# Two attentions and a state-space stage in a decoder kernel: value sums packed into one 128-column result, scores issued in pairs, operations of the state-space stage merged and part of its sums moved to GpSimd

**Profile.** How to read it: one execution, slowest core, us unless ns; L and a number is a source line. 1 busy time by engine, 2 the same in 40 slices (tenths; PEclk the granted TensorE clock), 3 DMA queues, 4 the chain that set the end, 5 groups by cost and what they waited for, 6 DMA issues and landing times. The chain is left out here.

```text
span 874.1 us, 12468 instructions; the slowest of 8 cores (862.8 to 874.1 us)
## 1 busy us (share of the span) xinstructions
PE 686.1 (78%) x3924; PEld 470.5 (54%) x3924; DVE 579.7 (66%) x1146; ACT 422.0 (48%) x1241; POOL 367.1 (42%) x354
## 2 busy tenths in 40 slices
PE   4899999552889657769688696967676899897896
PEld 1466677441456434447465464745553567673564
DVE  3445255456578704998898989888965445756786
ACT  2344355220555445666575655656312455643652
POOL 4224330212334325675674857576503334302343
PEclk9599699756899966979797897979785589997998
DMA  7730000100000005506051450606000000000000
GB/s 195 192 110 1 1 1 2 30 0 0 1 2 1 11 15 193 192 4 194 10 185 40 155 168 27 195 2 192 1 0 16 1 1 1 1 1 1 1 14 13
DMA packets 19903, 47.43 MB, mean 54 GB/s; under 512 B 6032, under 2 KB 8931, under 8 KB 19070
## 3 DMA queue, kind: packets, MB, share of 16 engines
q1 hardware_dynamic: 19838, 46.64, 17.5%
HBM read 45.85 MB, written 0.79 MB: 53 GB/s over the span
## 5 line engine op out<-in xcount | busy, mean ns | idle before, releaser
L2020 POOL TENSOR_TENSOR ss_push<-ss_b_all,ss_drive 128x512 f32<-128x512 f32 x128 | 163.1, 1298 | 50.9 <-DVE ss_state_ps L1889 26.1
L1581 PE MATMUL ss_y_ps<-ss_part,w_first_ident 128*128 128x256 f32 x512 | 144.7, 425 | 26.3 <-DVE ss_part L1898 26.1
L1889 DVE TENSOR_TENSOR_SCAN ss_state_ps<-ss_decay_ps,ss_push 128x512 f32<-128x512 f32 x112 | 137.6, 1229 | 16.7 <-ACT ss_decay_ps L1757 5.0
L1581 PEld LDWEIGHTS ss_y_ps<-ss_part,w_first_ident 128*128 128x128 f32 x512 | 103.3, 211 | 57.3 <-DVE ss_part L1898 39.5
L1757 ACT ACTIVATE ss_decay_ps<-ss_delta,ss_neg_a 128x254 f32<-128x254 f32 x224 | 95.6, 469 | 66.0 <-DVE ss_state_ps L1889 65.9
L1898 DVE TENSOR_TENSOR ss_part<-ss_state_ps,ss_c_all 128x512 f32<-128x512 f32 x128 | 86.7, 677 | 19.8 <-PE ss_y_ps L1581 19.8
L450 ACT ACTIVATE ca_probs<-ca_scores,ca_neg_max 128x128 f32<-128x128 f32 x128 | 45.6, 375 | 54.3 <-DVE ca_neg_max L517 54.2
L525 DVE COPY ca_probsT<-ca_pT 128x512 f32<-128x512 f32 x32 | 22.1, 691 | 68.6 <-PE ca_pT L358 68.6
L450 ACT ACTIVATE xa_probs<-xa_scores,xa_neg_max 128x77 f32<-128x77 f32 x128 | 40.2, 336 | 28.1 <-DVE xa_neg_max L517 28.1
L525 DVE COPY xa_probsT<-xa_pT 77x512 f32<-77x512 f32 x32 | 21.9, 685 | 44.9 <-PE xa_pT L358 44.8
L1335 POOL TENSOR_TENSOR em_hid_low<-em_hid,em_hid_high 128x512 f16<-128x512 f32 x24 | 27.7, 1158 | 52.6 <-ACT em_hid_high L1098 52.1
(11 more groups left out here) (419 smaller groups left out, 1751.4 us busy)
## 6 DMA issues: line engine op xcount, KB each, us to landing
ss_b_all<-bc_dram SPq DMA_DIRECT2D x32, 512.0 KB, 9.8
ss_c_all<-bc_dram SPq DMA_DIRECT2D x32, 512.0 KB, 10.1
w_moe_d_gate<-d_gate SPq DMA_DIRECT2D x1, 1024.0 KB
w_moe_d_up<-d_up SPq DMA_DIRECT2D x1, 1024.0 KB
w_moe_d_down<-d_down SPq DMA_DIRECT2D x1, 1024.0 KB
w_moe_e_gate<-e_gate SPq DMA_DIRECT2D x1, 1024.0 KB, 8.1
w_moe_e_up<-e_up SPq DMA_DIRECT2D x1, 1024.0 KB, 11.0
w_moe_e_down<-e_down SPq DMA_DIRECT2D x1, 1024.0 KB, 12.1
```

The source lines that it names most:

```text
L1581: last = nc.tensor.matmul(y_ps[:, h, 0:N], const["ident"][:], part[:, u % PARTS, i, :], start=False, stop=u == UNITS - 1 and i == CH - 1)
L1889: nc.vector.tensor_tensor_scan(flat(state_ps[:, n % SLOTS]), flat(decay_at(g, u)), flat(push[:, n % PUSHES]), 0.0, ALU.mult, ALU.add).then ...
L2020: nc.gpsimd.tensor_tensor(push[:, n % PUSHES], b_all[:, slot, CH * c:CH * c + CH], drive[:, slot, h, :].unsqueeze(1).to_broadcast([128, CH ...
```

**Old kernel.**

| what | value |
|---|---|
| time, median of 3 runs | 875.54 us (872.61 to 886.18) |
| profiled execution | 875.94 us, span of its slowest core 874.1 us |
| spans of the 8 cores | 862.8 to 874.1 us |
| granted TensorE clock, both dies | 0.853 and 0.851 |
| busy over the span | PE 78%, PEld 54%, DVE 66%, ACT 48%, POOL 42% |

**Reference program.**

```python
# attention (causal with ALiBi; the cross attention has no bias and 77 keys)
q = (einsum('bld,ed->ble', x, Wq) + bq).reshape(b, l, 16, 8).transpose(0, 2, 1, 3)   # k, v alike
scores = einsum('bhqd,bhkd->bhqk', q, k) / sqrt(8) + alibi_causal
attn = softmax(scores, axis=-1)
out = einsum('bhqk,bhkd->bhqd', attn, v).transpose(0, 2, 1, 3).reshape(b, l, d)
return einsum('bld,ed->ble', out, Wo) + bo
...
# Mamba block: 256 channels, 16 states
delta = softplus(x_dbl[..., :64] @ dt_w.T + dt_b)
def step(h, ins):
    d_t, B_t, C_t, u_t = ins
    h = h * exp(d_t[:, :, None] * A) + (d_t * u_t)[:, :, None] * B_t[:, None, :]
    return h, einsum('bds,bs->bd', h, C_t)
y = (scan(step) + xm * D_ssm) * silu(res)
return y @ out_w.T + out_b
...
x = layernorm(x + causal_attention(x)); x = layernorm(x + masked_attention_ffn(x, ctx)); x = layernorm(x + moe(x))
x = layernorm(x + mamba_layer(x));      x = layernorm(x + cross_attention(x, ctx));      x = layernorm(x + grouped_moe(x))
```

**Patch.** In both attentions the values get a packed layout, so that four matmuls that accumulate leave all 16 heads of a sequence in 128 columns; for each part of four heads the matmuls of four column groups stand beside each other. Reciprocals, normalisation and output projection shrink to 128 columns with it, and the bias of v is folded into the output bias. Scores are made for two units at a time, alternating between their row groups, with one causal mask matmul of 512 columns per unit in place of four of 128. VectorE takes the maxima one step ahead, and the transposed probabilities have eight buffers in place of two. In the state-space stage VectorE scans twice and then makes one product of 1024 columns, GpSimd makes one `push` of 1024 columns and adds the two states of each even unit (`fold`), so TensorE has one matmul for that unit in place of two; halves of 256 columns in softplus, gates and deltas are merged to 512; the scaling of x goes from VectorE to ScalarE.

```diff
-    SCORES = 3
+    SCORES = 4
+    LAST = UNITS * NG
+    LATER = 12
+    TURNED = 8
...
-        v = s.sb("v", [kn, 2, G, H, Q])
+        v = s.sb("v", [kn, 2, G, 4, HG * (Q + HD)])
         probs = s.sb("probs", [128, 2, 4, kn])
-        probsT = s.sb("probsT", [kn, 2, 4 * T])
+        probsT = s.sb("probsT", [kn, TURNED, 4 * T])
...
-        wide = s.sb("wide", [128, HG, 4, Q])
-        scale = s.sb("scale", [128, HG * T])
-        oT = s.sb("oT", [128, HG * T])
+        out_bias = s.sb("out_bias", [1, D])
+        wide = s.sb("wide", [128, H, HD])
+        scale = s.sb("scale", [128, T])
+        oT = s.sb("oT", [128, T])
...
-                            nc.tensor.matmul(dst, const["ones_row"][0:1, 0:kn], w["bv"][0:1, :], start=True, stop=False)
-                            last = nc.tensor.matmul(dst, src, w["wv"][:], start=False, stop=True)
+                            last = nc.tensor.matmul(dst, src, w["wv"][:], start=True, stop=True)
                     last.then_inc(proj_ready, 1)
...
+                def score_pair(n):
...
-                    after(pe, exped, n - SCORES + 1)
+                    after(pe, exped, n - SCORES + 2)
+                    if causal:
+                        for m in (n, n + 1):
+                            nc.tensor.matmul(scores[:, m % SCORES, :].rearrange("p (h k) -> p h k", h=HG), const["ident16"][:],
+                                             const["causal16"][:].unsqueeze(1).to_broadcast([128, HG, kn]), start=True, stop=False)
                     for hg in range(HG):
-                        dst = scores[:, n % SCORES, kn * hg:kn * hg + kn]
-                        if causal:
-                            nc.tensor.matmul(dst, const["ident16"][:], const["causal16"][:], start=True, stop=False)
-                        last = nc.tensor.matmul(dst, q[Q * j:Q * j + rows, slot, hg, T * b:T * b + T],
-                                                k[Q * j:Q * j + rows, slot, hg, b, :], start=not causal, stop=True)
+                        for m in (n, n + 1):
+                            j = m % 4
+                            last = nc.tensor.matmul(scores[:, m % SCORES, kn * hg:kn * hg + kn], q[Q * j:Q * j + rows, slot, hg, T * b:T * b + T],
+                                                    k[Q * j:Q * j + rows, slot, hg, b, :], start=not causal, stop=hg == HG - 1 or not causal)
                     last.then_inc(scored, 1)
...
-                def weigh_values(g, slot, u):
-                    b, j, n = u // 4, u % 4, UNITS * g + u
-                    pe.wait_ge(copied, n + 1)
-                    if j == 0:
-                        after(pe, normed, G * g + b - 1)
-                    for hg in range(HG):
-                        last = nc.tensor.matmul(sums[Q * j:Q * j + Q, b % 2, T * hg:T * hg + T], v[:, slot, b, 4 * j + hg, :],
-                                                probsT[:, u % 2, T * hg:T * hg + T], start=True, stop=True)
-                    last.then_inc(summed, 1)
+                def weigh_values(at, hg):
+                    g, b = at // G, at % G
+                    if hg == 0:
+                        pe.wait_ge(copied, 4 * at + 4)
+                        after(pe, resid, at - 1)
+                    for j in range(4):
+                        n = 4 * at + j
+                        last = nc.tensor.matmul(sums[Q * j:Q * j + Q, at % 2, 0:T], v[:, g % 2, b, j, Q * hg:Q * hg + Q],
+                                                probsT[:, n % TURNED, T * hg:T * hg + T], start=hg == 0, stop=hg == HG - 1)
+                    if hg == HG - 1:
+                        last.then_inc(summed, 1)
                 def turn_inverses(at):
                     pe.wait_ge(widened, at + 1)
-                    after(pe, resid, at)
-                    for hg in range(HG):
-                        last = nc.tensor.matmul(scale_ps[:, T * hg:T * hg + T], wide[:, hg].rearrange("p j i -> p (j i)"), const["ident"][:],
-                                                start=True, stop=True)
-                    last.then_inc(scaled, 1)
+                    nc.tensor.transpose(sums[:, at % 2, T:2 * T], wide[:].rearrange("p h e -> p (h e)"), const["ident"][:]).then_inc(scaled, 1)
                 def project_out(at):
                     pe.wait_ge(normed, at + 1)
-                    dst = scale_ps[:, 0:D]
-                    nc.tensor.matmul(dst, const["ones_row"][0:1, 0:T], w["bo"][0:1, :], start=True, stop=False)
-                    for hg in range(HG):
-                        last = nc.tensor.matmul(dst, oT[:, T * hg:T * hg + T], w["wo"][:, hg, :], start=False, stop=hg == HG - 1)
-                    last.then_inc(y_done, 1)
...
+                def step(t):
+                    g, u = t // UNITS, t % UNITS
+                    if 0 <= t - 1 < LAST:
+                        turn(t - 1)
+                    if t % 2 == 0 and t + 2 < LAST:
+                        score_pair(t + 2)
+                    if 0 <= t - 5 < LAST:
+                        weigh_values((t - 5) // 4, (t - 5) % 4)
+                        if (t - 5) % 4 == 3:
+                            turn_inverses((t - 5) // 4)
+                    if g + 1 < NG and u in at_step:
+                        project(g + 1, (g + 1) % 2, at_step[u])
+                    if t % 4 == 3 and 11 <= t < LAST + 11:
+                        project_out(t // 4 - 2)
...
+                nc.tensor.matmul(scores[0:1, SCORES - 1, 0:D], w["bv"][:], w["wo"][:], start=True, stop=True).then_inc(out_bias_ps, 1)
...
-                def maxima(g, u):
-                    n = UNITS * g + u
-                    dve.wait_ge(scored, n + 1)
+                def maxima(n):
+                    dve.wait_ge(scored, n // 2 + 1)
                     after(dve, exped, n - SCORES + 1)
                     nc.vector.tensor_reduce(neg_max[:, n % SCORES], scores[:, n % SCORES, 0:4 * kn].rearrange("p (h k) -> p h k", h=4),
                                             AX.X, ALU.max, negate=True).then_inc(maxed, 1)
...
                 def normalise(at, slot):
-                    dve.wait_ge(summed, 4 * at + 4)
+                    dve.wait_ge(summed, at + 1)
                     dve.wait_ge(scale_ok, at + 1)
                     after(dve, y_done, at)
-                    nc.vector.tensor_tensor(oT[:], sums[:, slot, :], scale[:], ALU.mult).then_inc(normed, 1)
+                    nc.vector.tensor_tensor(oT[:], sums[:, slot, 0:T], scale[:], ALU.mult).then_inc(normed, 1)
                 def add_x(at, b):
                     dve.wait_ge(y_done, at + 1)
-                    nc.vector.tensor_tensor(r[:, b:b + 1, :], scale_ps[:, 0:D].unsqueeze(1), x[:, seq_range(at, 1), :], ALU.add).then_inc(resid, 1)
...
+                def step(t):
+                    g, u = t // UNITS, t % UNITS
+                    if t + 1 < LAST:
+                        maxima(t + 1)
+                    if 0 <= t - 1 < LAST:
+                        copy_turned(t - 1)
+                    if g + 1 < NG and u - 1 in at_step:
+                        evict_k(g + 1, (g + 1) % 2, at_step[u - 1])
+                    if t % 4 == 1 and 5 <= t < LAST + 5:
+                        invert(t // 4 - 1)
+                    if t % 4 == 2 and 10 <= t < LAST + 10:
+                        normalise(t // 4 - 2, t // 4 % 2)
+                    if t % 4 == 0 and 12 <= t < LAST + 12:
+                        if x_loaded is not None and t == 12:
+                            dve.wait_ge(x_loaded, 16)
+                        add_x(t // 4 - 3, (t // 4 - 3) % G)
...
+    FOLDED, FOLD_BEHIND = tuple(range(0, UNITS, 2)), 6
...
-                    pe.wait_ge(weighted, n + 1)
-                    for i in range(CH):
-                        last = nc.tensor.matmul(y_ps[:, h, 0:N], const["ident"][:], part[:, u % PARTS, i, :], start=False,
-                                                stop=u == UNITS - 1 and i == CH - 1)
+                    if u in FOLDED:
+                        pe.wait_ge(part_folded, folds(g, u))
+                        last = nc.tensor.matmul(y_ps[:, h, 0:N], const["ident"][:], folded_part[:, (folds(g, u) - 1) % 2, :], start=False, stop=False)
+                    else:
+                        pe.wait_ge(weighted, n // 2 + 1)
+                        for i in range(CH):
+                            last = nc.tensor.matmul(y_ps[:, h, 0:N], const["ident"][:], part[:, u % PARTS, i, :], start=False,
+                                                    stop=u == UNITS - 1 and i == CH - 1)
                     last.then_inc(summed, 1)
...
+                def scale_x(g):
+                    act.wait_ge(rms_ok, g + 1)
+                    src, first = source(g)
+                    for b in range(G):
+                        nc.scalar.activation(xn[:, b:b + 1, :], seqs(src, first + b, 1), ACT.Copy, scale=mean_sq[:, b:b + 1]).then_inc(scaled_x, 1)
...
-                    for h in range(2):
-                        act.wait_ge(z_copied, 2 * g + h + 1)
```

(138 more changed lines are left out.)

186 lines of the change are left out of this document (71 added, 115 removed).

**Outcome.** Run time went down by 10.3%.

The changed kernel takes 783.56 us (median of 6 runs, 778.58 to 790.19) against 874.08 us for the kernel before (median of 6). The ratio is 0.897 with a 95% interval of 0.892 to 0.903, so it is faster by 90.5 us. Some kernels had single executions that were a few per cent longer at a lower granted clock on one half of the chip; they stand in the medians and spreads given, and the ratios leave them out. The profiled execution has a span of 776.8 us on its slowest core.

The account below looks back on a forecast made before the run. The prediction took TensorE to bound both attentions and VectorE the state-space stage. Savings of 37 us in the causal attention, 23 us in the cross attention and 18 us in the state-space stage sum to 78 us: 798 us, between 765 and 838.

Parts of the forecast that it names:

- Both attentions are bound by TensorE: Both attentions: TensorE sets the time, busy 137.3 of 146 us in the causal one, 109.6 of 122 us in the cross attention.
- The rival, a deeper pipeline: Attentions, from the follow-up experiments: maxima a step ahead and eight buffers took waits away, not less TensorE work; no chance given.
- Value sums overlap in different column groups, 19 us: Causal attention: four value-sum matmuls in different column groups overlap, so half of 38.2 us of TensorE time, 19 us, goes.
- Mask matmuls, 15 us: Causal attention: 128 mask matmuls (31.2 us) become 32 of four times the columns, which saves 15 us.
- Inverses and projection at a quarter of the width, 8 us: Causal attention: inverses and output projection at a quarter of the width save some 8 us.
- Cross attention, 23 us: Cross attention: the same sums and projection as in the causal one, but no mask, save 23 us of 122.
- State-space stage, 18 us net: State-space stage, taken as bound by VectorE: savings on products, softplus, scaling and waiting, less 5 us, give 18 us net.
- The products: State-space stage: 128 products of 677 ns become 64, which saves 9 us by a fixed part of some 140 ns each.
- merged softplus: State-space stage: merged softplus operations and the moved scaling of x take about 10 us off VectorE together.
- The wait for the sums: State-space stage: of VectorE's 19.8 us of waiting for the sums, 4 us were booked as saved.
- the additions, booked at 5 us: State-space stage: 64 additions on GpSimd, with products that directly follow their scan, were booked as 5 us lost.
- The emptier TensorE is granted a lower clock: Part of the way to a slower kernel, with late GpSimd and non-overlapping sums: 885 us; slower had a chance of 0.02.

**Why the prediction was right in its direction, and which of its terms were mis-sized.**

The main cause of the gain is the form in which the causal mask is added to the scores. Before, each head group had a mask matmul of 128 columns and then a score matmul, sixteen alternating matmuls for two units, 0.16 us apart at full clock and 0.22 us at half; after, each unit has one mask matmul of 512 columns and four score matmuls in a row, 0.85 us for two units. With that form alone put back the changed kernel took 829.24 us in place of 783.56 us, 45.7 of the 90.5 us, all of it in the causal attention, where TensorE was then busy 109.1 of 114 us at a granted clock of 0.60 against 0.89. With the value sums put back in their old kind of order in both kernels, the same edit took the causal attention from 119.8 to 157.1 us, so the form is worth 37 to 46 us. Whether the width of the masks or their place between the scores makes it was not tried by itself; the distances speak for the place, 0.16 us for each entry of the alternation against 0.056 us for each pair of scores in a row and 0.065 us for 128 columns of a wide mask.

- "Both attentions are bound by TensorE": right for the causal attention, and likely for the cross attention. The first got 53.3 us shorter and the second 20.1 us; TensorE's busy time in the first fell from 137.3 of 146 us to 58.6 of 75 us, and mask matmuls put back there came back as time. In the cross attention value sums put back gave no time back, as the granted clock rose with them; but within one kernel its length followed the clock, from 97.3 us at 0.73 to 106.7 us at 0.60. The rival, a deeper pipeline, is out as the main cause: with the maxima taken a step later, as before, the kernel took 786.90 us, 3.3 us more, and with masks and value sums put back together the causal attention ended at 157.1 us against 165.3 us before, which leaves 8.2 us for all else. The eight buffers for transposed probabilities were not tried by themselves, and in the cross attention nothing bounds their share.
- "Value sums overlap in different column groups, 19 us": the overlap is real (eight entries in 0.43 us, and in 1.06 us with neighbours in the same column group), its worth was mis-sized. With the overlap undone the kernel took 791.64 us, 8.1 us more, 7.8 of it in the causal attention; beside masks in their old form it was worth nothing (158.1 us with it, 157.1 us without). Two things keep it small. In the causal attention TensorE had 16 us of idle time by then. And the granted clock rose when the overlap was undone, from 0.89 to 1.00 in the causal attention and from 0.60 to 0.84 in the cross attention, whose length stayed at 105 to 106 us.
- "Mask matmuls, 15 us": the term that was most wrong, by a factor of two and a half to three (37 to 46 us). The prediction priced the masks from their own 31.2 us of busy time. But a mask and a score stood in alternation, the score's 30.7 us lay between them, and both shrank together; and with the masks back in their old form TensorE was full and at the lower clock, where each of them is longer. The order of the scores within a pair of units has no part in it: with the scores in the order of the units the kernel took 782.02 us. The pairing itself stood in every run.
- "Inverses and projection at a quarter of the width, 8 us": in busy time 22.9 us became 12.5 us (8.5, 10.2 and 4.2 us before; 2.9, 4.8 and 4.8 us after). No run isolates what this is worth in time.
- "Cross attention, 23 us": measured 20.1 us, though not by the step named. The order of the value sums, which it shares with the causal attention, gives 1 us there (105.9 us with the overlap undone, 104.8 with it). What gives the 20 us was not isolated; the narrower inverses and projection (23.7 us of busy time before, 16.4 us after, the latter at the lower clock) and the scores (10.4 to 6.1 us) are what the trace offers.
- "State-space stage, 18 us net": measured 19.4 us, but with its terms astray. Without the additions on GpSimd the stage took 328.6 us, 32.5 us under before where 23 were booked, and the additions took 13.1 us back where 5 were booked. The products gave 8.4 us for 9. The scaling of x took its 5.6 us off VectorE, yet the merged softplus gave nothing: three operations were 18.1 us before and are 19.0 us after, since one of them now takes 946 ns where it takes 683 ns undisturbed. The wait for the sums fell by 13.5 us where 4 were booked, and not through the additions: without them it was smaller still, 4.7 us. And the additions, booked at 5 us, cost 14.7 us in the whole kernel: without them it took 768.82 us. They did not make VectorE wait longer for GpSimd's results, as had been feared (2.6 us for the pushes with and without them); they moved GpSimd's pushes onto the scans that read two operands from SBUF, which took 2095 ns on average in place of 1578 ns. These scans, the softplus operation and small ones of the layer norm make 14.0 us.
- "The emptier TensorE is granted a lower clock", named as part of the way to a slower kernel: it happened, in the cross attention, 0.85 before and 0.59 after. It did not turn the sign. Being emptier is not what went with the lower clock, though: with the masks put back TensorE was busy 109.1 of 114 us at 0.60, and with the overlap of the value sums undone the cross attention was granted 0.84 at 78.2 of 85 us.

The total came to 90.5 us where 78 were forecast, inside the range given. That it is so near is in part luck: a mask term that was 22 to 31 us too small, sums that were 11 us and more too large, a wait that was 9 us too small and additions that were 8 to 10 us too cheap partly cancel.

**What to carry to other kernels.**

Price a small matmul by its distance to the next start within its sequence, and not by its group's busy time: where two kinds alternate, taking one of them out from between the other shortens both, and here one wide mask ahead of four scores, in place of four narrow ones between them, was worth up to half of the whole gain. Before work is moved to GpSimd, look which of VectorE's operations read both operands from SBUF at that time: additions that relieved TensorE of work for which it had room cost 14.7 us. An overlap on TensorE that is clear in the timeline may be taken back by the granted clock, so compare the clock of the stretch before booking it.

**What the runs showed of the hardware.**

- The granted clock followed the overlap of column groups. In three pairs of kernels or stages that differ only in the order of the value sums, the overlapping order had the lower clock on all cores looked at: 0.89 to 0.95 against 1.00, 0.60 to 0.64 against 0.84 or 0.85, and 0.61 to 0.65 against 0.84 to 0.93. In two of the three the stage took the same time within 1.1 us either way. Why the clock falls, the runs don't show.
- Mask and score matmuls of 128 columns in alternation started 0.16 us apart at full clock and 0.22 us at half, so half the clock costs them a factor of 1.4, not 2; eight score matmuls in a row took 0.40 us.
- Score matmuls of two units in different row groups started two at a time, every 0.056 us at full clock, whether the program alternated between the units or gave four of one and then four of the other. The four scores of a single unit, of 77 columns in the kernel before, started one at a time, 0.03 to 0.05 us apart.
- A scan over 512 columns took 1.2 us with its decays in PSUM whatever GpSimd did, and up to 3.3 us with both operands in SBUF beside a push; the push went from 2.35 to 3.27 us. An operation on 128x2 elements with both operands in SBUF took 2.24 us where a push started with it and 0.16 us where none ran.
